# Four graph convolutions: order of the products at their start, and the layer norm taken into the loop over chunks

## Chip, cores and metric

One Trainium2 chip (trn2), one core. The metric is the device time of one execution in microseconds, the slowest core's (here the only one). Everything is fp32 in the part that matters.

## The reference, cut to what matters

The program is a chain of four graph networks over 3125 nodes with 64 features and 100000 edges. The change touches the second, four convolutions one after another:

```python
def transformer_conv(h, src, dst, Wq, bq, Wk, bk, Wv, bv, Ws, bs):
    q, k, v = h @ Wq + bq, h @ Wk + bk, h @ Wv + bv
    logits = sum(q[dst] * k[src], axis=-1) / sqrt(d)
    a = softmax of logits over the edges with the same dst
    return segment_sum(a * v[src], dst) + h @ Ws + bs

h = relu(layernorm(transformer_conv(x, ...), ln0_g, ln0_b))
for i in range(3):
    h = relu(layernorm(transformer_conv(h, ...) + h, ln_g[i], ln_b[i]))
```

The model around it gives `x = layernorm(x + h)` (no gain or offset) after the last one.

## The kernel before, in words

**Dense attention.** The nodes are padded to 25 chunks of 128 (NC = 25, NP = 3200). For a chunk of 128 destination nodes (partitions) the kernel computes the scores against all 3125 source nodes, adds the logarithm of the number of edges between each pair ("logs", one 128x3125 tile a chunk), and takes an ordinary softmax along the row. Chunk after chunk, `Softmax` (L897) holds the parts: VectorE's `vector_peak` (L1074) adds logs to a pair of score banks and takes the maximum, four pairs a chunk; `vector_neg` (L1095) turns the four maxima into a bias; ScalarE's `scalar_exp` (L1058) takes the exponential in two halves with its sum in `parts`; TensorE's `turn` (L1013) transposes seven groups of blocks into banks 4 to 6 of PSUM; ScalarE (`scalar_even`, L1053, groups 0, 2, 4, 6) and VectorE (`vector_odd`, L1103, groups 1, 3, 5) copy them to `esT`; `apply` (L1021) multiplies with the values `v` into bank 7, even blocks into its lower 64 partitions and odd ones into the upper 64. `vector_out` (L1108) copies bank 7 to `sums`, and `fold_sums` (L1041) adds the two halves for all chunks after the loop with 25 matmuls against `fold`.

**A layer** is `conv_phase` (L1129) in a phase of its own (L98, with a barrier of all engines at its end, L104). *Start:* SP loads 14 small weight tiles (L1160 to L1165), then the first three tiles of logs (L957); TensorE transposes `h` (L1177), VectorE copies it as a whole to `hT` (L1258); all queries (L1186), a whole copy by ScalarE (L1333), all keys (L1186 again), a whole copy (L1335), all values and skips (L1190), two whole copies by VectorE (L1261, L1262); only then the scores of chunks 0 and 1. *Loop over chunks:* the bodies at L1214 (TensorE), L1283 (VectorE) and L1349 (ScalarE); body c works on chunk c and on the scores of chunk c+2. TensorE's order is turn 0 1 2, look 0 1, apply 0 1, turn 3 4, apply 2, turn 5, apply 3, turn 6, look 2 3, apply 4 5 6, where look(b) is score pair b of chunk c+2 in banks 0 and 1 (b even) or 2 and 3 (b odd). *End:* `vector_mean` (L1119) scales by one over the sums, skips and old `h` are added, `norm_vector` (L749) with ScalarE's square root (L766), gain, offset and relu, all on tiles of 25 x 64 elements a partition (L1309 to L1324); in layer 3 a second norm (L1327, L1328).

**Layer 0** also makes the logs. GpSimd gathers two 128x3200 tiles of running counts for each chunk (`pool_counts`, L978; the second, `before`, has two buffers, so it waits for `counted`), VectorE subtracts them (`vector_counts`, L995), ScalarE takes the logarithm (`scalar_logs`, L1001), VectorE clamps it (`vector_logs`, L1007), SP stores it for layers 1 to 3 (L952). Its loop is unrolled; those of layers 1 to 3 are loops on the engines with three bodies, and waits in them are on register values.

All of it is tied by semaphores, and each engine's order is written out by hand. `Steps.do` (L70) is one VectorE instruction and a wait for its end.

## Time and profile before

| | us |
|---|---|
| median of 3 runs | 4346.35 (4343.77 to 4351.42) |
| the profiled execution's own time | 4343.04 |
| its span, first to last instruction | 4341.2 |
| TensorE busy | 2855.0 (66%) |
| VectorE busy | 2925.0 (67%) |
| ScalarE busy | 1237.4 (29%) |
| GpSimd busy | 1795.8 (41%) |
| mean granted TensorE clock | 0.803 |

All times come from one profiled execution. Engines are PE (TensorE), PEld (its weight loads), DVE (VectorE), ACT (ScalarE), POOL (GpSimd) and SP. A name such as `c_pa` is the tile `pa` of a convolution's phase, L1092 a line of the kernel. fp32 matmuls appear as two records each. Times in square brackets are the idle time ahead of an instruction, with what ended it. The four convolutions lie at 1304 to 2783 us of the span. The granted clock is a share of 2.4 GHz.

### The profile page before, as it was taken

Reading aid. Unit: us, or ns where it says so; the run is one execution under the profiler, and the core shown is the slowest. Engines: PE = TensorE matmul, PEld = TensorE weight load, DVE = VectorE, ACT = ScalarE, POOL = GpSimd, SP = SyncE. Lnnn points to the kernel's source line nnn. Section 1 sums busy time; section 2 is a strip of 40 time slices with the busy share of each in tenths; the row PEclk is TensorE's granted clock in tenths of the full one; section 3 lists DMA queues with packets and bytes.
Section 4 is the critical chain, followed back from the end, with each engine's and each line's share of the span. In section 5 each row is a group of like instructions: output and inputs, shape, how many; then the busy total and the mean of one; then the engine's idle time right before and its main releaser. Section 6 shows DMA issues by size and latency. Waiting matters only on the chain. (4 is left out here: it accounts for less than half of the span.)

```text
span 4341.2 us, 59280 instructions
## 1 busy us (share of the span) xinstructions
PE 2855.0 (66%) x19390; PEld 2081.3 (48%) x19390; DVE 2925.0 (67%) x4448; ACT 1237.4 (29%) x1942; POOL 1795.8 (41%) x1781
## 2 busy tenths in 40 slices
PE   1455565555533777699699699526676776673597
PEld 1233333333312544466466466315566665573365
DVE  8577777777334888466466466536777877784796
ACT  0111111111202677255255255101111111110384
POOL 6677777777621221000000000067777777762000
PEclk9877777777656889899799799656777777786698
DMA  5466667666404787244144144044656656551252
GB/s 194 95 168 170 175 170 176 169 172 173 92 10 182 304 324 303 77 161 148 60 164 148 46 176 149 1 75 87 116 110 122 115 112 120 114 108 38 90 205 82
DMA packets 736160, 596.76 MB, mean 137 GB/s; under 512 B 485079, under 2 KB 675348, under 8 KB 712524
## 3 DMA queue, kind: packets, MB, share of 16 engines
q1 hardware_dynamic: 462650, 389.91, 31.7%
q0 software_dynamic: 62080, 138.85, 11.3%
q10 hardware_dynamic: 211282, 66.03, 6.3%
q8 instruction: 92, 1.51, 0.1%
q14 instruction: 56, 0.46, 0.0%
HBM read 393.98 MB, written 200.61 MB: 137 GB/s over the span
## 5 line engine op out<-in xcount | busy, mean ns | idle before, releaser
L523 POOL DMA_INDIRECT ms_got_s<-table_src,ms_st_src x782 | 794.1, 1016 | 245.8 <-issue 236.2
L1613 POOL DMA_INDIRECT sh_got_s<-sheaf_src,sh_st_src x782 | 773.7, 989 | 243.3 <-issue 237.7
L1092 DVE CUSTOM_DVE_ANT_0 c_xs<-c_pa,c_logs 128x1024 f32<-128x1024 f32 (+1 forms) x400 | 379.1, 967 | 197.0 <-PE c_pa L1203 117.7
L126 POOL DMA_INDIRECT spread<-dst_tab,first_idx x25 | 24.3, 972 | 1133.2 <-DVEq L100 1125.9
L1036 PE MATMUL c_pa<-c_esT,c_v 128*64 128x128 f32 (+1 forms) x5000 | 400.8, 287 | 87.7 <-DVE c_esT L1106 61.2
L1795 PE MATMUL sh_pin<-ident,sh_term 128*128 128x128 f32 x3200 | 415.8, 297 | 21.9 <-DVEq L1711 21.9
L1795 PEld LDWEIGHTS sh_pin<-ident,sh_term 128*128 128x128 f32 x3200 | 413.5, 214 | 23.1 <-DVEq L1711 23.1
L1036 PEld LDWEIGHTS c_pa<-c_esT,c_v 128*64 128x64 f32 (+1 forms) x5000 | 278.6, 139 | 226.4 <-issue 119.8
L1203 PE MATMUL c_pa<-c_kT,c_q_st 64*128 64x512 f32 (+1 forms) x800 | 344.4, 552 | 43.3 <-DVE c_peaks L1092 27.8
L1018 PE MATMUL c_pa<-ident,c_xs 128*128 128x128 f32 x2500 | 370.6, 287 | 0.0
L653 PE MATMUL ms_pc<-ms_hot_l,ms_hot_x 128*125 128x256 bf16 (+1 forms) x1408 | 204.5, 305 | 199.3 <-DVE ms_hot_l L557 198.8
L1062 ACT ACTIVATE c_xs<-c_xs,c_neg 128x1536 f32<-128x1536 f32 x200 | 317.7, 1589 | 57.9 <-DVE c_neg L1101 57.7
L1206 PE MATMUL c_pa<-c_kT,c_q_st 64*128 64x512 f32 x600 | 327.1, 655 | 0.0
L653 PEld LDWEIGHTS ms_pc<-ms_hot_l,ms_hot_x 128*125 128x125 bf16 x1408 | 167.3, 176 | 327.7 <-issue 327.2
L574 DVE TENSOR_TENSOR ms_sums<-ms_pc,ms_sums 125x256 f32<-125x256 f32 x704 | 297.2, 422 | 27.7 <-DVE ms_run_max L598 9.6
L1056 ACT ACTIVATE c_esT<-c_pa 128x512 f32<-128x512 f32 (+1 forms) x400 | 204.1, 514 | 374.1 <-PE c_pa L1018 373.4
L1018 PEld LDWEIGHTS c_pa<-ident,c_xs 128*128 128x128 f32 x2500 | 276.6, 143 | 71.3 <-issue 71.0
L1106 DVE COPY c_esT<-c_pa 128x512 f32<-128x512 f32 x300 | 206.6, 689 | 135.0 <-PE c_pa L1018 134.7
L1811 PE MATMUL sh_pout<-ident,sh_run 128*128 128x128 f32 x400 | 87.5, 359 | 232.7 <-ACT sh_out_t L1874 232.7
L1706 DVE TENSOR_TENSOR sh_term<-sh_got_s,sh_pin 128x2048 f32<-128x2048 f32 x104 | 230.8, 2280 | 0.9
L1203 PEld LDWEIGHTS c_pa<-c_kT,c_q_st 64*128 64x128 f32 x800 | 139.7, 195 | 185.2 <-issue 135.2
L1726 DVE TENSOR_TENSOR_SCAN sh_run<-sh_cont,sh_run,sh_pin 128x512 f32<-128x512 f32 x100 | 128.0, 1280 | 106.9 <-PE sh_pin L1795 103.0
(373 smaller groups left out, 4948.0 us busy)
## 6 DMA issues: line engine op xcount, KB each, us to landing
c_logs<-logs SPq DMA_DIRECT2D x75, 1562.5 KB, 6.5
prefix<-ms_sums SPq DMA_DIRECT2D x44, 1792.0 KB
logs<-c_logs SPq DMA_DIRECT2D x25, 1562.5 KB, 7.4
at_logs<-logs SPq DMA_DIRECT2D x25, 1562.5 KB
runs<-ms_out_t ACTq DMA_DIRECT2D x200, 128.0 KB
sh_cont<-cont SPq DMA_DIRECT2D x100, 256.0 KB, 6.6
sums<-sh_out_t ACTq DMA_DIRECT2D x100, 256.0 KB
ms_seq<-in_dst_seq SPq DMA_DIRECT2D x200, 64.1 KB
```

The source lines that it names most:

```text
L523: pool.indirect_dma_start(got_s[u][:, i, q, :], None, dram["table_src"], bass.IndirectOffsetOnAxis(st_src[u][:, i, q:q + 1].bitcast(U32), ...
L574: dve.tensor_tensor(sums[u][:, at:at + 2, :], pc[j % 4][0:ND5 * HI, 2 * g:2 * g + 2, :], base.to_broadcast([ND5 * HI, 2, LOW]), ALU.add).t ...
L653: ins = pe.matmul(pc[j % 4][0:ND5 * HI, i:end, :], hot_x[k % 2][:, 4 * h + i, 0:ND5 * HI], hot_l[k % 2][:, 4 * h + i, :].rearrange("p (o n ...
L1018: ins = pe.transpose(self.pa[0:m, 4 + g % 3, P * j:P * j + P], self.xs[i % self.ring][:, P * k:P * k + m], ident)
L1036: ins = pe.matmul(self.pa[lo:lo + F, 7, 0:P], self.v[0:m, k, :], self.esT[0:m, k, :], start=(k < 2), stop=(k >= NC - 2), tile_position=(0, ...
L1062: act.activation(part, part, ACT.Exp, bias=self.neg[i % self.unroll][:, 0:1], accum_out=self.parts[:, ds(c * 2 + h, 1)]).then_inc(self.exp ...
L1092: dve.tensor_tensor_reduce(xs[:, lo:lo + m], scores(b, lo, m), logs[:, lo:lo + m], 1.0, -3e38, ALU.add, ALU.max, self.peaks[:, b:b + 1]).t ...
L1203: ins = pe.matmul(pa[:, 2 * (b % 2), 0:min(m, SW)], q[0:F, :], kT[0:F, lo:lo + min(m, SW)], start=True, stop=True, tile_position=(0, 0))
L1206: ins = pe.matmul(pa[:, 2 * (b % 2) + 1, 0:m - SW], q[F:P, :], kT[F:P, lo + SW:lo + m], start=True, stop=True, tile_position=(F, 0))
L1613: pool.indirect_dma_start(got_s[r][:, 4 * i + k, :], None, dram["sheaf_src"], bass.IndirectOffsetOnAxis(st_src[u][:, i, k:k + 1].bitcast(U ...
L1706: s.mark(dve.tensor_tensor(terms[k][:, :, :].rearrange("p t (a h) -> p t a h", a=4), got_s[r][:, :, 2 * H16 + H16 * b:2 * H16 + H16 * (b + ...
L1795: ins = pe.matmul(pin[j % 2][:, P * (i % 4):P * (i % 4) + P], term[:, 4 * i + 2 * k:4 * i + 2 * k + 2, :].rearrange("p t f -> p (t f)"), k ...
```

## The change

Four parts, all around `conv_phase`.

1. **Weights.** Two sets of weight tiles are allocated ahead of the node phase, and each phase loads the next layer's set with 12 small loads: the node phase layer 0's, layer l layer l+1's (behind the three loads of logs; in layer 0 ahead of its first store). Keys are 64 columns wide now instead of twice the same 64.
2. **Start.** Transposes, copies and products go bank by bank (512 nodes). The first query bank, then all key banks, even ones to the lower and odd ones to the upper 64 partitions; then the scores of chunks 0 and 1 with the other query banks, and the values and skips, between them. Old `h` is added to the skips when they are copied. GpSimd writes the row of ones.
3. **Loop.** ScalarE copies the sums of chunk c at the end of its body into a ring of three. TensorE folds chunk c-1 into bank 3 between look(3) and apply(4) of body c, and waits ahead of look(1) until VectorE has read the fold before. VectorE takes mean and variance of chunk c-1 at the end of its body (`join`, five instructions) and norm, gain, offset and relu of chunk c-2 between odd(5) and peak(2) (`finish`, three; in layer 3 six, and `settle`, one, for the second norm). GpSimd makes 1/sqrt(variance + eps) between the two (`root`, an addition and a power of -0.5).
4. **End.** Only the last two chunks' steps are left behind the loop.

```diff
@@ node_phase, sync
+            load_conv_weights(sp, io, keep["conv"][0], 0, weighted)
+            sp.wait_ge(weighted, 16 * CONV_LOADS)
@@ Softmax
-    def load(self, sp):
+    def load(self, sp, meanwhile=lambda: None):
...
+    def scalar_sums(self, act, c, i):
+        lo = P * (i % self.ring)
+        act.wait_ge(self.weighed, c + 1)
+        act.activation(self.sums[:, lo:lo + P], self.pa[:, 7, 0:P], ACT.Copy).then_inc(self.summed, 1)
@@ conv_phase, gpsimd
+            pool.memset(hT[F:AUG, :], 1.0).then_inc(blank, 1)
...
+            def root(n, i, k=0):
+                of, to = (last_moments[:, 1:2], last_rstd) if k else (moments[:, i % 3, 1:2], rstd[i % 3])
+                pool.wait_ge(last_known if k else spread_known, n)
+                known = last_variance if k else variance
+                pool.tensor_scalar(known[:, :], of, LN_EPS, None, ALU.add).then_inc(guarded, 1)
+                pool.wait_ge(guarded, n * 2 + (k - 1) if l == 3 else n)
+                pool.tensor_tensor(to[:, :], known[:, :], power[:, :], ALU.pow).then_inc(last_rooted if k else rooted, 1)
             if l == 0:
-                sm.pool_counts(pool, keep["upto"], keep["upto_before"])
+                sm.pool_counts(pool, keep["upto"], keep["upto_before"], lambda c: root(c - 6 + 1, c - 6) if c >= 6 else None)
@@ conv_phase, tensor
+            pe.wait_ge(blank, 2)
+            flipped(0)
+            q_product(0)
+            for g in range(NG):
+                lo, m = BANKS[g]
+                half = F * (g % 2)
+                flipped(g)
+                pe.matmul(pa[half:half + F, g, 0:m], weights["k"][:, :], hT[0:AUG, lo:lo + m], start=True, stop=True,
+                          tile_position=(0, half)).then_inc(k_made, 1)
...
+            first(0)
+            pe.wait_ge(k_even, 2)
+            first(1)
+            more_q(1)
+            more_q(2)
+            first(2)
+            more_q(3)
+            first(3)
+            more_q(4)
+            scores(1, 1, 0)
+            more_q(5)
+            more_q(6)
+            scores(1, 1, 1)
+            vs_product(0)
+            vs_product(1)
+            scores(1, 1, 2)
+            vs_product(2)
+            vs_product(3)
+            scores(1, 1, 3)
+            for g in (4, 5, 6):
+                vs_product(g)
+            pe.wait_ge(vs_out, NG)
+            pe.sem_inc(read_back, 1)
+
+            def fold(c, i):
+                pe.wait_ge(read_back, c + 1)
+                if type(c) is int and c + 3 >= NC:
+                    pe.wait_ge(sm.peaked, NC * NS)
+                pe.matmul(pa[:, 3, 0:F], sm.sums[:, P * (i % 3):P * (i % 3) + P], sm.fold[:, :], start=True, stop=True).then_inc(sm.folded, 1)
...
                 look(0)
+                if i:
+                    pe.wait_ge(read_back, c)
                 look(1)
...
                 look(3)
+                if i:
+                    fold(earlier(1), i - 1)
                 apply(4)
...
-            sm.fold_sums(pe)
+            pe.wait_ge(sm.summed, NC + 1)
+            fold(NC - 1, NC - 1)
@@ conv_phase, vector
+            def join(c, i, s):
+                a, m = joined[:, i % 3, :], moments[:, i % 3, :]
+                dve.wait_ge(sm.ready, 1)
+                dve.wait_ge(sm.exped, c * 2 + 2)
+                s.do(dve.tensor_scalar(den[:, :], sm.parts[:, ds(c * 2, 1)], sm.parts[:, ds(c * 2 + 1, 1)], 1e-30, ALU.add, ALU.max))
+                s.do(dve.reciprocal(den[:, :], den[:, :]))
+                dve.wait_ge(sm.folded, c + 1)
+                s.do(dve.scalar_tensor_tensor(a, pa[:, 3, 0:F], den[:, 0:1], chunk(res, c), ALU.mult, ALU.add))
+                dve.sem_inc(read_back, 1)
+                s.do(dve.bn_stats(stats[:, :], a))
+                dve.sem_inc(halved, 1)
+                dve.bn_aggr(m, stats[:, :]).then_inc(spread_known, 1)
+
+            def finish(c, i, s):
+                a, m = joined[:, i % 3, :], moments[:, i % 3, :]
+                dve.wait_ge(spread_known, c + 1)
+                s.do(dve.scalar_tensor_tensor(a, a, m[:, 0:1], weights["gain"][:, :], ALU.subtract, ALU.mult))
+                dve.wait_ge(rooted, c + 1)
+                s.do(dve.scalar_tensor_tensor(a, a, rstd[i % 3][:, 0:1], weights["offset"][:, :], ALU.mult, ALU.add))
+                if l < 3:
+                    s.mark(dve.tensor_scalar(chunk(keep["h"], c), a, 0.0, None, ALU.max))
+                    return
...
                 sm.vector_odd(dve, c, 5)
+                if i > 1:
+                    finish(earlier(2), i - 2, stage_steps(earlier(2), 0))
                 peak(2)
...
                 logs(1)
-                sm.vector_out(dve, c, i)
+                if i:
+                    join(earlier(1), i - 1, stage_steps(earlier(2), 1))
+                if l == 3 and i > 1:
+                    settle(earlier(2), stage_steps(earlier(2), 2))
                 if l == 0 and sm.has(c + 4):
                     sm.vector_counts(dve, c + 4)
...
@@ conv_phase, scalar
+            q_rows(0)
+            act.wait_ge(q_out, 1)
+            stage(0, 0)
+            for g in (0, 2, 4, 6):
+                lo, m = BANKS[g]
+                act.wait_ge(k_made, g + 1)
+                act.activation(kT[0:F, lo:lo + m], pa[0:F, g, 0:m], ACT.Copy).then_inc(k_even, 1)
+            stage(1, 1)
+            stage(2, 2)
             if l == 0:
                 for c in range(3):
                     sm.scalar_logs(act, c)
+            for g in range(1, NG):
+                q_rows(g)
...
                     sm.scalar_exp(act, c + 1, i + 1, 1)
+                sm.scalar_sums(act, c, i)
```

## Rows read from the trace of the kernel before

**Rows 1.** The page: busy us, share of the span and instructions, by engine.

```profile
PE 2855.0 (66%) x19390; PEld 2081.3 (48%) x19390; DVE 2925.0 (67%) x4448; ACT 1237.4 (29%) x1942; POOL 1795.8 (41%) x1781
```

**Rows 2.** Windows: busy us PE, PEld, DVE, ACT, POOL; clock, DMA, GB/s.

```profile
1422.00:1755.00 333.00, 256.00 (x2019) 166.80 (x2016) 277.98 (x375) 236.89 (x287) 62.46 (x39) 0.91 0.79 303
...
1852.50:1952.80 100.30, 100.30 (x893) 67.85 (x892) 63.20 (x141) 54.20 (x90) 0.00 (x0) 1.00 0.44 160
```

**Rows 3.** Timeline, ends of layers 0 and 3: start, us, what, [idle].

```profile
1762.42 5.79 PE L1044 MATMUL c_pa<-c_fold,c_sums 128*128 128x64 f32 x50 [0.38 <-DVE c_sums L1110]
...
1786.08 0.99 DVE L1324 TENSOR_SCALAR h<-c_xs 128x1600 f32<-128x1600 f32 x1
1788.26 4.80 PE L1177 MATMUL c_pa<-ident,h 128*64 128x128 f32 x25 [20.05 <-PEq L104]
...
2743.93 5.79 PE L1044 MATMUL c_pa<-c_fold,c_sums 128*128 128x64 f32 x50 [0.38 <-DVE c_sums L1110]
...
2783.51 5.50 PE L1424 MATMUL st_pt<-ident,x 128*64 128x128 f32 x25 [33.79 <-PEq L104]
```

**Rows 4.** Lines by form: count, busy us, mean ns; small operations.

```profile
L1117 DVE TENSOR_TENSOR c_fold<-ident 128x64 f32<-128x64 f32 x4 | 0.9, 224 | 0.1
...
L754 DVE TENSOR_TENSOR c_xs<-c_res,c_ln_mean 128x1600 f32<-128x1600 f32 x5 | 9.1, 1825 | 0.2
...
L236 POOL MEMSET su_shifts<- 128x512 f32 x1 | 0.5, 526 | 0.1
```

**Rows 5.** Timeline, start of layer 1.

```profile
1799.44 7.10 PE L1186 MATMUL c_pa<-c_esT,c_wq 128*128 128x512 f32 x14 [6.38 <-DMA c_offset<-in_L_gnn_ln_b]
...
1815.87 0.19 PEld L1186 LDWEIGHTS c_pa<-c_esT,c_wk 128*128 128x128 f32 x1 [0.24 <-issue]
...
1819.61 7.41 PE L1190 MATMUL c_pa<-c_wvs,c_esT 128*128 128x128 f32 x50 [2.93 <-ACT c_kT L1335]
...
1830.88 1.19 PE L1203 MATMUL c_pa<-c_kT,c_q_st 64*128 64x512 f32 x1 [3.87 <-DVE c_res L1262]
...
1842.08 1.29 PEld L1018 LDWEIGHTS c_pa<-ident,c_xs 128*128 128x128 f32 x12
```

**Rows 6.** Timeline, start of layer 0: GpSimd, VectorE, TensorE.

```profile
1305.17 0.94 POOL L985 DMA_INDIRECT c_logs<-prefix,upto  x1 [77.47 <-POOLq L104]
...
1361.90 6.73 DVE L999 TENSOR_TENSOR c_logs<-c_logs,c_before 128x3125 f32<-128x3125 f32 x2
...
1365.58 3.87 POOL L989 DMA_INDIRECT c_before<-prefix,upto_before  x1 [54.49 <-DVE c_logs L999]
...
1375.63 3.42 DVE L999 TENSOR_TENSOR c_logs<-c_logs,c_before 128x3125 f32<-128x3125 f32 x1 [7.00 <-DMA c_before<-prefix,upto_before]
...
1396.38 1.53 PE L1018 MATMUL c_pa<-ident,c_xs 128*128 128x128 f32 x12
```

**Rows 7.** Timeline, one chunk of layer 1's loop.

```profile
1952.46 0.16 DVE L1098 TENSOR_REDUCE c_neg<-c_peaks 128x1 f32<-128x4 f32 x1
...
1952.66 0.15 DVE L1101 TENSOR_SCALAR c_neg<-c_neg 128x1 f32<-128x1 f32 x1
...
1953.83 0.69 PE L1203 MATMUL c_pa<-c_kT,c_q_st 64*128 64x512 f32 x1
...
1955.75 1.09 PE L1036 MATMUL c_pa<-c_esT,c_v 128*64 128x128 f32 x16
...
1961.09 1.22 DVE L1092 CUSTOM_DVE_ANT_0 c_xs<-c_pa,c_logs 128x1024 f32<-128x1024 f32 x1 [1.19 <-PE c_pa L1203]
...
1962.39 1.29 PEld L1018 LDWEIGHTS c_pa<-ident,c_xs 128*128 128x128 f32 x12 [0.17 <-issue]
```

**Rows 8.** Layer 0's loop, VectorE: lines with counts, timeline, waits.

```profile
L999 DVE TENSOR_TENSOR c_logs<-c_logs,c_before 128x3125 f32<-128x3125 f32 x21 | 71.6, 3409 | 6.3 <-DMA c_before<-prefix,upto_before 6.2
...
1560.44 0.28 DVE L1110 COPY c_sums<-c_pa 128x128 f32<-128x128 f32 x1
...
DVE c_xs L1092 <- PE c_pa L1203: 33.3, 22, 2.8
```

More of the change, by code:

```diff
@@ L909, in __init__ @@
         self.v = ph.sb("v", [P, NC, F])
-        self.sums = ph.sb("sums", [P, NP])
+        self.sums = ph.sb("sums", [P, NP if whole else ring * P])
         self.fold = ph.sb("fold", [P, F])
-        self.parts, self.den = ph.sb("parts", [P, 2 * NC]), ph.sb("den", [P, NC])
+        self.parts = ph.sb("parts", [P, 2 * NC])
+        if whole:
+            self.den = ph.sb("den_all", [P, NC])
         self.peaks = ph.sb("peaks", [P, NS])
@@ L976, in load, with pool_counts @@
                 again(c % n)
-    def pool_counts(self, pool, upto, before):
+    def pool_counts(self, pool, upto, before, after):
         def gather(c):
@@ L1139, in conv_phase @@
-        mid, square, agg = (t[:, 0:NC * F].rearrange("p (c f) -> p c f", f=F) for t in sm.xs)
-        w = norm_scratch(ph, mid, square)
+        sm = Softmax(nc, ph, dram, l, ring=3, buffers=3, unroll=3, ahead=2, counts=(l == 0), whole=False)
+        joined, scaled = ph.sb("joined", [P, 3, F]), ph.sb("scaled", [P, F])
+        den, stats, moments = ph.sb("den", [P, 1]), ph.sb("stats", [P, 6]), ph.sb("moments", [P, 3, 2])
+        variance, last_variance, power = (ph.sb(n, [P, 1]) for n in ("variance", "last_variance", "power"))
@@ new lines, in conv_phase, with loop @@
+        block = ph.block()
+        h = keep["x"] if l == 0 else keep["h"]
+        BANKS = [(SW * b, min(SW, NP - SW * b)) for b in range(NG)]
+        Q_BANK = {0: 7, 1: 4, 2: 5, 3: 6, 4: 7, 5: 4, 6: 5}
+        VS_BANK = (6, 7, 4, 5, 6, 7, 4)
+        def loop(eng, body):
+            if l == 0:
+                for c in range(NC):
+                    body(c, c, lambda back, c=c: c - back)
+                return
+            for c in range(2):
+                body(c, c, lambda back, c=c: c - back)
+            turns = (NC - 5) // 3
+            with eng.Fori(0, turns) as it:
+                for i in range(2, 5):
+                    body(it * 3 + i, i, lambda back, i=i: it * 3 + (i - back))
+            for c in range(3 * turns + 2, NC):
+                body(c, c, lambda back, c=c: c - back)
@@ new lines, in _ @@
+            if l == 0:
+                sm.pool_counts(pool, keep["upto"], keep["upto_before"], lambda c: root(c - 6 + 1, c - 6) if c >= 6 else None)
+                for n in range(NC - 6, NC):
+                    root(n + 1, n)
+            else:
+                pool.reg_mov(turn, 1)
+                root(1, 0)
+                with pool.Fori(0, (NC - 1) // 3):
+                    for i in range(3):
+                        now = pool.snap(turn)
+                        pool.wait_ge(blank, 1)
+                        if l == 3:
+                            root(now, i, 1)
+                        pool.reg_add(turn, turn, 1)
+                        then = pool.snap(turn)
+                        pool.wait_ge(blank, 1)
+                        root(then, i + 1)
+                if l == 3:
+                    root(NC, NC - 1, 1)
@@ L1188, in _, with flipped @@
-            pe.wait_ge(acted, 2)
-            for c in range(NC):
-                ins = pe.matmul(flat[:, P * c:P * c + P], hT[:, P * c:P * c + P], wvs[:, :], start=True, stop=True)
-            ins.then_inc(mm, 1)
-            pe.wait_ge(copied, 2)
+            for g in range(NG):
+                for k, m in GROUPS[g]:
+                    ins = pe.transpose(flat[0:F, P * k:P * k + P], h[:, k, :], keep["ident"][:, :])
+                ins.then_inc(turned, 1)
+            def flipped(g):
+                pe.wait_ge(flipped_odd if g % 2 else flipped_even, g // 2 + 1)
@@ new lines, in q_product, with more_q @@
+            def q_product(g):
+                lo, m = BANKS[g]
+                pe.matmul(pa[:, Q_BANK[g], 0:m], weights["q"][:, :], hT[0:AUG, lo:lo + m], start=True, stop=True).then_inc(q_made, 1)
+            def more_q(g):
+                if g in (1, 3):
+                    pe.wait_ge(k_even, 3 if g == 1 else 4)
+                elif g == 2:
+                    pe.wait_ge(k_odd, 3)
+                else:
+                    pe.wait_ge(q_out, {4: 1, 5: 2, 6: 3}[g])
+                q_product(g)
@@ new lines, in vs_product @@
+            def vs_product(g):
+                if g < 4:
+                    pe.wait_ge(q_out, g + 4)
+                else:
+                    pe.wait_ge(vs_out, g - 3)
+                for j, (k, m) in enumerate(GROUPS[g]):
+                    ins = pe.matmul(pa[:, VS_BANK[g], P * j:P * j + P], hT[0:AUG, P * k:P * k + P], weights["vs"][:, :],
+                                    start=True, stop=True)
+                ins.then_inc(vs_made, 1)
+            pe.wait_ge(blank, 2)
+            flipped(0)
```

206 lines of the change are left out of this document (120 added, 86 removed).

## The prediction

> **What bounds the kernel now.** The page's busy times come first: TensorE 66% and VectorE 67% of the span [rows 1], so neither is the bound throughout, and the question is which stretch has which limit. The view by windows answers it for the convolutions [rows 2]. In layer 1's loop (ten chunks in 100.3 us, 10.03 us each) TensorE is busy all the time at full clock, 2.4 GHz, and VectorE 63.2 us, 6.3 a chunk. In layer 0's loop VectorE is busy 278 of 333 us, TensorE 256 at a mean clock of 0.91, and DMA 0.79: a ring of dependent steps rather than one engine.
>
> Then the timeline at the seams. Here all engines wait for one another. **End of a layer** [rows 3]: from the first fold (1762.42; the last copy of sums lies 0.4 ahead of it) to the next layer's first transpose (1788.26) 25.8 us pass, 26.2 with the copy: the 25 folds take 5.79, then VectorE runs whole-tile operations (1.82 us each [rows 4]) one after another; `h` is done at 1787.07, and 1.2 us are the change of phase. Layer 3's end takes 2743.93 to 2783.51, 40.0 us with the copy, for its second norm; layers 1 and 2 take layer 0's plus the addition of `h`, 28.0. **Start of layers 1 to 3** [rows 5]: first transpose 1788.26, queries 1799.44 (they wait for the weights), keys and values behind whole-tile copies, first scores 1830.88, first transposes of the loop 1842.08: 53.8 us. **Start of layer 0** [rows 6]: the first transposes of the loop are at 1396.38, 91.2 us after the first gather's issue at 1305.17, because the counts start only at 1361.90, behind all products, though their gathers had long been issued; the third count waits again for a gather that counts(0) releases, until 1375.63.
>
> **Part 1, the ends.** Nearly all of the norm goes into the loop. Left behind the last chunk: ScalarE's copy of sums 0.3 us, one fold 0.23 (5.79 over 25), VectorE's join and finish, GpSimd's two operations. VectorE prices: a 128x64 operation 0.224 [rows 4]; a dependent pair of 128x1 ones starts 0.20 apart [rows 7]. No row shows bn_stats or bn_aggr, so I take the pair's 0.20 and up. So three of join (0.25, 0.25, 0.2), two of finish (0.25, 0.2), GpSimd 2 x 0.3, below its memset of 512 elements at 0.526 [rows 4], since no row shows pow there; six hops of about 0.15 (my estimate from 1.2 for the change of phase), and 1.2. That is 4.2 us. Bounds: 3 and, if pow costs a gather's 0.94 or more, 7. Gains: layer 0 26.2 - 4.2 = **22**; layers 1 and 2 **24** each; layer 3, with four more small operations and two of GpSimd (6.3), **34**. Together -104. ScalarE's square root and its table load go too; they are hidden today.
>
> **Part 2, starts of layers 1 to 3.** Weights are already there, so nothing waits for a DMA; SP issues 12 instead of 14 small loads, behind the three loads of logs instead of ahead of them, so logs come sooner. In the node phase 12 more issues lie on a SP that has nothing else to do. GpSimd's memset of one row of 3200 elements is 3.2 us by its 512 in 0.526 [rows 4], covered by the 4.8 us of transposes. Then per layer: transposes 4.8 (still half clock at first, as now); query bank 0 and keys 0.86 a bank of 512 (two records 0.43 apart at full clock [rows 5]), 6.2; then, up to the loop, eight score blocks 6.4 (two pairs take 1.92 in the loop, 1953.83 to 1955.75 [rows 7]), the other queries 4.5, values and skips 7.4 (x50 [rows 5]), 18.3, plus 2.5 for hops and the last copy. 31.8 against 53.8: **-22** each, -66. VectorE's part of it, less than two chunks of the loop (6.3 each) and 14 copies of 256 elements (0.4 each, between 0.224 for 64 and 1.82 for 1600), lies beside. If TensorE stays at 1.2 GHz through the products it is -14; with no hops -25.
>
> **Part 3, start of layer 0.** The gathers start 3.2 us later (memset, then issue). A lone gather took 1365.58 to 1375.63, 10 us [rows 6]; the first pair I take at 12, so counts(0) at 1320 instead of 1361.9 (bounds: 1316 as a single gather's, 1330 if it has to wait for all five). Its release of the next gather gives counts(2) at 1334 instead of 1375.6. From there to the first turn 20.8 us now, and 9 more as queries and values share the stretch: about 1364 against 1396.4. A later gather wait of some 5 us is half gone: **-35**; bounds -20 and -45.
>
> **Part 4, layer 0's loop.** The ring runs: counts, ScalarE's logarithms and copy, TensorE's apply, turn and score, peak, neg, half a log pass, sums, counts [rows 8]. Counts, 21 in the window, stand once in a turn of it. Join takes the place of the 0.28 us copy just ahead of counts: five operations, 1.15 us, +0.87 on the ring. Finish (0.7 us) stands before peak(2), where VectorE waits for scores (33.3 us in 22 waits, up to 2.8): nothing. A mean clock of 0.91 [rows 2] says that TensorE is at 1.2 GHz in parts, after waits, and longer waits may add to them. 21 x 0.87 = 18, plus 4 for this: **+22**; bounds 0 (the gather was last) and +50 (TensorE's 3 us on the ring doubled in most chunks). Gathers and GpSimd's roots share a queue; the root of chunk c-6 is ready when gather(c) is issued, and the next gather has its peak to wait for anyway: nothing, while that holds.
>
> **Part 5, loops of layers 1 to 3.** TensorE is the bound, so its fold is paid: 0.23 plus a gap of 0.17 at a change of kind of matmul, as ahead of a turn [rows 7]: 0.40 x 72 = **+29**; bounds 0.23 (+17) and 0.8 (+58). VectorE gains eight steps less the copy of sums: 6.3 + 1.55 = 7.9 us (layer 3 some 9) of 10.4. Join ends near 1954.1, when odd(1)'s group has just been turned (1953.8); odd(1) then ends at 1954.8, and the applies that want it start at 1955.75. Finish fits in the 1.19 us ahead of peak(2) [rows 7]. The new wait of look(1) for join's read of bank 3 is met at 1953.7; TensorE gets there at 1954.8, half way between 1953.83 and 1955.75. Behind that wait stands all of TensorE's chunk, so this is the one to fear. ScalarE's sums wait for the last apply (1962.4), and its next copy waits for the turn behind that anyway.
>
> On the price of many small tiles the rows show 0.224 for 64 elements against 1.82 for 1600 [rows 4], that is 0.224 a chunk against 0.073. Eight small steps in 97 chunks are 155 us of VectorE's time at 0.20 each, where the whole-tile ends took it 4 x 20. With VectorE the bound everywhere the change would so lose 75 us; with 10.03 - 6.32 = 3.7 us of VectorE idle in each chunk of three layers [rows 2] it costs only layer 0's ring, and I go by that. The Trainium skill (VectorE: DVE Perf Modes, section on the TRN2 errata) speaks against the change here: each instruction from SBUF pays a fixed extra latency, so tiles should hold 512 elements or more. By that rule the whole loss would be due, which is rival 4's side.
>
> **Sum.** -104 - 66 - 35 + 22 + 29 = -154, from the profiled execution's own 4343.0 (span 4341.2): 4189. The median of the runs shown is 3.3 higher: **4192**. A change within 0.2% (9 us) can't be told from none.
>
> **Rivals.**
> 1. The small steps cost more than the rows say (waits on register values inside the loop, layer 3's VectorE full, more slow-clock chunks in layer 0): +25 in layer 0 and +30 in layers 1 to 3. For it: 1.19 us is little room, and layer 3's finish has six steps. 4247; chance 0.20.
> 2. Products between scores don't overlap, or TensorE stays cold: starts save 8 less in each of layers 1 to 3 and 10 less in layer 0. 4226; 0.08.
> 3. The starts go better and folds hide in gaps: 4192 - 35 = 4157; 0.07.
> 4. **Slower.** VectorE becomes the bound of every chunk and TensorE waits at look(1) for join. Place: join's third step, against the 1954.8 above. The point from which it decides: savings at the seams are 205 us, so 97 chunks must lose 2.1 us each; VectorE needs 12.1 us a chunk once its eight steps take 0.76 each (6.0 + 8 x 0.76) instead of 0.2. At 3 us a chunk 291 - 205 = +86: 4432. For it: as above, and waits on register values ahead of each step. Against it: the neg pair, 0.20 apart in this same kind of loop [rows 7]. 0.04.
> 5. GpSimd's roots come late. They share its queue with the gathers, whose issue takes 0.94 [rows 6] and up to 3.87. A root has some 6 us from join (1954) to the finish that wants it (1960). Only if it takes 11 does finish wait 5: in layer 0 and the ends 125 + 20, so 4337; in every layer also the other 72 chunks, 360 more, 4697 and slower. 0.02 for each.
> That the change doesn't do what it says isn't seen in the diff; rival 2 is the near form.
>
> **Numbers.** Forecast 0.57; rivals as above, in all 1. Faster: 0.57 + 0.20 + 0.08 + 0.07 + 0.02, less 0.01 left for no change: 0.93; slower 0.04 + 0.02. The range takes in rivals 1 to 3 and most of the bounds: 4145 to 4260.
>
> **What would show it.** Between the last apply of a layer and the next layer's transposes 4 to 5 us (6 to 7 in layer 3). First turn of layer 1 some 32 us after its first transpose. Counts(0) some 16 us after layer 0's start. Period 10.4 in layers 1 to 3 with TensorE still busy throughout, near 16 in layer 0. Wrong would be: a wait of TensorE for join, turns over 38 us after the start, or a period over 11.

## The result, and the profile after

The changed kernel took **4191.99 us**, the median of 4 runs (4189.56 to 4204.39), beside 4348.89 for the kernel before in the same runs (4343.77 to 4357.92). The ratio is **0.9643**, 95% interval 0.9617 to 0.9668: 157 us or 3.6% faster. The prediction said 4192.0 (4145 to 4260), faster with 0.93. Its total was right; several of its terms were not, and the sections below say which.

One thing first, or the table can't be read: the profiled execution after is the slowest of the four (own time 4204.39, span 4202.6), and all it has above the others lies in layer 0's loop. The same kernel run again gave 4191.57 (4187.15 to 4195.04, 5 runs; ratio 0.9646, 0.9633 to 0.9659), and its profiled execution (4187.15, span 4185.3) stands in the table as "again".

The stages, read off the timelines. *Start*: a layer's first transpose of `h` to the loop's first transpose. *Loop*: from there to the end of the last apply. *End*: from there to the next phase's first transpose. *Period*: mean distance of VectorE's neg over 15 chunks. *Predicted change* is the recorded term, for layer 0's start and loop with its 35 split into 32 and 2.5.

| us | before | predicted change | after | again | change, after / again |
|---|---|---|---|---|---|
| layer 0 start | 91.8 | -32 | 71.2 | 71.0 | -21 |
| layer 0 loop | 365.7 | +22 - 2.5 | 386.1 | 365.1 | +20 / -1 |
| layer 0 end | 26.2 | -22 | 9.7 | 9.7 | -17 |
| layers 1 to 3 starts | 163.1 | -66 | 84.9 | 84.6 | -78 |
| layers 1 to 3 loops | 733.4 | +29 | 763.2 | 763.2 | +30 |
| layers 1 to 3 ends | 98.7 | -82 | 21.9 | 21.9 | -77 |
| period, layer 0 | 15.0 | 16 | 16.9 | 15.5 | |
| period, layers 1 to 3 | 10.03 | 10.4 | 10.39 | 10.39 | |

The stages add up to 142 us less (163 in "again"), the span fell by 139 (156). The rest lies ahead of them: layer 0's first transpose comes at 1307.56 (1310.79 in "again"), at 1304.54 before, and the node phase ahead of it starts that late already (1196.1, 1199.2 and 1202.0), where nothing was changed.

The page, busy times by engine, where [rows 1] stood:

```profile
PE 2857.8 (68%) x19390; PEld 2080.7 (50%) x19390; DVE 2985.7 (71%) x5199; ACT 1265.4 (30%) x2083; POOL 1946.8 (46%) x2039
```

VectorE is 61 us busier with 751 instructions more, and TensorE as busy as before. The windows of layer 0's loop and of layer 1's, to be read against [rows 2]:

```profile
1416.00:1745.00 329.00, 260.81 (x1817) 167.30 (x1818) 282.27 (x479) 222.17 (x281) 117.21 (x76) 0.84 0.75 284
1850.00:1950.00 100.00, 100.00 (x881) 68.45 (x880) 74.96 (x206) 54.55 (x96) 7.09 (x18) 1.00 0.41 147
```

Layer 1: TensorE is busy 100 of 100 us at full clock, as before, and VectorE 7.5 us in each 10 where it had 6.3: the bound has not moved. The same stretch of layer 0 in the execution "again":

```profile
1416.00:1735.00 319.00, 243.69 (x1913) 158.22 (x1911) 292.18 (x502) 226.60 (x290) 120.06 (x80) 0.94 0.78 299
```

The granted clock is 0.94 against 0.84. In "again" most chunks take 15.1 and 15.6 us in turn; in the profiled execution after, ten in a row take 17.1. I call these two gaits. Both are this kernel.

**Ends.** Timeline behind the last chunk of layer 0, and the last two rows behind layer 1, against [rows 3]:

```profile
1764.89 0.28 ACT L1126 ACTIVATE c_sums<-c_pa 128x128 f32<-128x128 f32 x1 [1.28 <-PE c_pa L1043]
1765.22 0.43 PE L1348 MATMUL c_pa<-c_fold,c_sums 128*128 128x64 f32 x2 [0.37 <-ACT c_sums L1126]
...
1768.38 0.31 POOL L1232 TENSOR_SCALAR c_variance<-c_moments 128x1 f32<-128x1 f32 x1 [2.05 <-DVE c_moments L1466]
1768.77 0.57 POOL L1234 TENSOR_TENSOR c_rstd<-c_variance,c_power 128x1 f32<-128x1 f32 x1
1769.77 0.20 DVE L1475 TENSOR_SCALAR h<-c_joined 128x64 f32<-128x64 f32 x1
...
1774.51 0.82 PE L1260 MATMUL c_pa<-ident,h 128*64 128x128 f32 x3 [8.85 <-PEq L104]
...
2062.01 0.20 DVE L1475 TENSOR_SCALAR h<-c_joined 128x64 f32<-128x64 f32 x1
...
2063.18 1.03 PE L1260 MATMUL c_pa<-ident,h 128*64 128x128 f32 x4 [5.68 <-PEq L104]
```

Copy of sums 0.28, one fold 0.43, a root of 0.31 and 0.57; the last `h` ends 5.1 us after the copy starts. Then 4.5 us pass in which no engine computes: the change of phase, taken at 1.2. Behind layer 1 it is 1.0.

The instructions of the sequencers show who comes last. At the end of a phase each engine has a DRAIN (L100) ahead of the barrier. GpSimd's, behind layer 0 after, behind layer 1 after, and behind layer 0 before:

```profile
L100 POOLq DRAIN  x1: 4777/4777/4777, 1768.7 to 1768.7; - x1
...
L100 POOLq DRAIN  x1: 548/548/548, 2061.1 to 2061.1; - x1
...
L100 POOLq DRAIN  x1: 19267/19267/19267, 1708.7 to 1708.7; - x1
```

After, it starts at 1768.7 with GpSimd's last root and is over at 1773.5, 3.5 us behind the end of the last `h`; the others wait for it. Before, it took 19.3 us, but from 1708.7 on, and nobody waited, since `h` was done at 1787.07. Layer 0's is the only phase of the four with gathers on GpSimd; whether they are the reason, no run shows.

**Start of layer 1**, against [rows 5]: keys, the values of two groups, the loop's first transposes.

```profile
1779.91 3.01 PE L1296 MATMUL c_pa<-c_esT,conv_wk 65*64 65x512 f32 x14
...
1793.60 2.05 PE L1285 MATMUL c_pa<-conv_wvs,c_esT 65*128 65x128 f32 x16
...
1802.23 1.09 PE L1025 MATMUL c_pa<-ident,c_xs 128*128 128x128 f32 x4 [0.98 <-DVE c_res L1420]
```

**Start of layer 0**, against [rows 6]: VectorE, then TensorE, then ScalarE.

```profile
1323.20 3.42 DVE L1006 TENSOR_TENSOR c_logs<-c_logs,c_before 128x3125 f32<-128x3125 f32 x1 [7.00 <-DMA c_before<-prefix,upto_before]
1331.43 3.42 DVE L1006 TENSOR_TENSOR c_logs<-c_logs,c_before 128x3125 f32<-128x3125 f32 x1 [4.81 <-DMA c_before<-prefix,upto_before]
1339.09 3.42 DVE L1006 TENSOR_TENSOR c_logs<-c_logs,c_before 128x3125 f32<-128x3125 f32 x1 [4.25 <-DMA c_before<-prefix,upto_before]
1342.42 6.87 DVE L1018 SCALAR_TENSOR_TENSOR c_logs<-c_logs 128x1536 f32<-128x1536 f32 x4
1349.32 1.22 DVE L1099 CUSTOM_DVE_ANT_0 c_xs<-c_pa,c_logs 128x1024 f32<-128x1024 f32 x1
...
1359.55 1.23 DVE L1099 CUSTOM_DVE_ANT_0 c_xs<-c_pa,c_logs 128x1024 f32<-128x1024 f32 x1 [3.42 <-PE c_pa L1311]
```

```profile
1317.49 1.98 PE L1268 MATMUL c_pa<-c_esT,conv_wq 65*128 65x512 f32 x4
1350.70 1.19 PE L1308 MATMUL c_pa<-c_kT,c_q_st 64*128 64x512 f32 x1 [31.23 <-DVE c_peaks L1099]
...
1378.77 1.51 PE L1025 MATMUL c_pa<-ident,c_xs 128*128 128x128 f32 x6 [0.78 <-DVE c_res L1422]
```

```profile
1342.54 3.09 ACT L1012 ACTIVATE c_logs<-c_logs,c_tiny 128x1536 f32<-128x1536 f32 x2 [4.57 <-DVE c_logs L1006]
1345.53 1.06 ACT L1536 ACTIVATE c_qT<-c_pa 128x512 f32<-128x512 f32 x2
```

Counts(0) starts 15.6 us after the layer's first transpose, as predicted ("some 16"). But see who waits for whom from there. TensorE's queue has the third score pair of chunk 0 ahead of four query banks and all values. That pair needs a bank which VectorE's first peak frees, and VectorE's queue has three counts and four halves of logs (6.87 us) ahead of that peak. So TensorE stands for 31 us with products left to do, until the first peak is over at 1350.5. (ScalarE has the logarithms of three chunks ahead of its query copies, and copies at 1345.53 what TensorE had made at 1317.5; here the peak comes later still.) When TensorE comes back its products cost double (values 3.78 us for two groups, 2.05 in layer 1), and VectorE waits 3.4 us for a score.

**One chunk of layer 3's loop**, the one with the most small steps, against [rows 7]:

```profile
2472.84 0.43 PE L1348 MATMUL c_pa<-c_fold,c_sums 128*128 128x64 f32 x2
...
2473.31 1.22 DVE L1099 CUSTOM_DVE_ANT_0 c_xs<-c_pa,c_logs 128x1024 f32<-128x1024 f32 x1
...
2475.75 0.28 DVE L1462 SCALAR_TENSOR_TENSOR c_joined<-c_pa,c_den,c_res 128x64 f32<-128x64 f32 x1 [0.17 <-DVE c_den L1460]
...
2477.01 0.59 PE L1308 MATMUL c_pa<-c_kT,c_q_st 64*128 64x512 f32 x1
```

The fold is there (0.43, of which 0.36 are its cost by the period). Peak(2) stands directly behind finish, with no idle time left ahead of it (1.19 before), and join's read of bank 3 (2475.75, 0.28) is done 1 us before look(1) (2477.01) writes there. TensorE's waits in layer 0's loop, for VectorE's copies (groups 1, 3, 5) and for ScalarE's, total, times and longest:

```profile
PE c_pa L1043 <- DVE c_esT L1113: 54.9, 19, 3.2
PE c_pa L1043 <- ACT c_esT L1063: 12.4, 19, 1.3
```

### The profile page after: what moved, and what is told of

The parts are those of the page before. It is cut to its first block and busy times, and to the rows that moved or that the text cites. A ratio compares the mean times of both kernels' runs of the same rounds, so it can differ in the third digit from the quotient of the medians.

```text
span 4202.6 us, 61591 instructions
## 1 busy us (share of the span) xinstructions
PE 2857.8 (68%) x19390; PEld 2080.7 (50%) x19390; DVE 2985.7 (71%) x5199; ACT 1265.4 (30%) x2083; POOL 1946.8 (46%) x2039
## 5 line engine op out<-in xcount | busy, mean ns | idle before, releaser
L1232 POOL TENSOR_SCALAR c_variance<-c_moments 128x1 f32<-128x1 f32 x100 | 82.3, 823 | 686.1 <-DVE c_moments L1466 686.0
L1025 PE MATMUL c_pa<-ident,c_xs 128*128 128x128 f32 x2500 | 385.3, 295 | 3.7 <-DVE c_res L1420 2.9
L1025 PEld LDWEIGHTS c_pa<-ident,c_xs 128*128 128x128 f32 x2500 | 288.3, 147 | 77.4 <-issue 77.1
```

The lines of the kernel that those rows point to most:

```text
L1025: ins = pe.transpose(self.pa[0:m, 4 + g % 3, P * j:P * j + P], self.xs[i % self.ring][:, P * k:P * k + m], ident)
```

## The experiments

All medians are of runs beside the kernel before on the same chip; the stages are those of the profiled execution. Two more kernels ran once each, for their profiles (e6 4196.22, e7 4207.46).

| kernel | us | ratio, 95% | L0 start / loop / end | period L0 |
|---|---|---|---|---|
| e0_again | 4191.57 | 0.9646, 0.9633 to 0.9659 | 71.0 / 365.1 / 9.7 | 15.50 |
| e1_start_only | 4234.85 | 0.9740, 0.9724 to 0.9756 | 70.9 / 351.6 / 26.3 | 14.84 |
| e2_join_late | 4235.98 | 0.9746, 0.9733 to 0.9760 | 70.8 / 411.4 / 9.7 | 17.76 |
| e3_l0_start | 4177.89 | 0.9611, 0.9597 to 0.9625 | 47.4 / 385.1 / 9.7 | 15.65 |
| e4_sums_vector | 4205.98 | 0.9690, 0.9664 to 0.9717 | 71.0 / 384.8 / 10.9 | 16.41 |
| e5_keys_apart | 4191.71 | 0.9655, 0.9634 to 0.9676 | 71.5 / 365.1 / 9.7 | 15.50 |
| e8_act_first | 4186.77 | 0.9635, 0.9621 to 0.9648 | 70.8 / 368.4 / 9.7 | 15.77 |
| e9_odd_first | 4178.09 | 0.9606, 0.9593 to 0.9619 | 71.1 / 351.1 / 9.7 | 14.82 |
| e10_best | 4161.93 | 0.9573, 0.9560 to 0.9586 | 46.0 / 361.5 / 9.7 | 14.88 |
| e11_best_five | 4151.11 | 0.9549, 0.9535 to 0.9564 | 46.0 / 358.3 / 9.0 | 14.61 |

**The same kernel again.** No edit.

> The changed kernel once more, unedited. Theory (the profiled execution after was an outlier inside layer 0): the median is 4190 to 4195 again, and in a profiled execution near that time layers 1 to 3 take what they took (869.95 us from first transpose of layer 1 to the phase behind the convolutions) while layer 0 takes some 10 us less than 466.95. Rival (the extra is spread over the kernel, as a clock or a memory effect would spread it): the period of 10.39 us in layers 1 to 3 is shorter too.

As the theory had it, layers 1 to 3 are the same within 0.2 us. Layer 0 is 21 shorter, where some 10 were expected.

**The starts alone.**

```diff
-                if i:
-                    fold(earlier(1), i - 1)
...
-                if i:
-                    join(earlier(1), i - 1, stage_steps(earlier(2), 1))
...
+                sm.vector_out(dve, c, i)
...
+            sm.vector_mean(dve, s, agg)
+            norm_vector(dve, s, w, 1, res[:, :, :], agg)
```

> The new starts (weights ahead, keys first) with the old loops and the old ends: sums by VectorE, no fold in the loop, mean and norm over whole tiles behind the loop. By the stages of the profile the starts are worth 26 us in each of layers 1 to 3 and 21 in layer 0, so some 99 less than the kernel before: 4250 (4244 to 4256). The period of layers 1 to 3 is 10.03 again, that of layer 0 about 1.1 less than after. Ends and loops together are then worth 4250 - 4192 = 58 (82 in ends of layers 1 to 3 and layer 0's 17, less 26 for folds and 20 for layer 0's joins). Rival (starts and ends overlap, so that with the old end the weights' loads or the change of phase are hidden anyway): over 4265 or under 4235.

4234.85, 111 less than before, 9 below the lower end expected and just under the rival's bound of 4235. The starts, and the periods of layers 1 to 3, came as said; what came on top is layer 0's loop, 14 us shorter than before with nothing in it changed. By these two profiled executions the start thus gave layer 0 35 us in all, 21 ahead of the first turn and 14 behind it. It also moved 5 us each way in layers 1 to 3: their loops are 738.1 (733.4 before) and their ends 93.4 (98.7), as old `h` is added earlier. The rest of the change is worth 4234.85 - 4191.57 = 43: ends 88 (layer by layer 17, 20, 20, 32, from this kernel), folds 25 against it, which leaves 20 for join and finish in layer 0. This 20 is what is left of medians and profiles together, not a measured stage.

**Join behind counts.**

```diff
                 sm.vector_odd(dve, c, 1)
+                if l == 0 and i > 1:
+                    join(earlier(2), i - 2, stage_steps(earlier(3), 1))
                 peak(0)
```

> In layer 0 the join of a chunk goes behind the counts and the next chunk's odd(1), just ahead of peak(0), instead of ahead of the counts. Theory (the ring of counts, logarithms, scores and peaks sets the period, and join's 1.1 us stands on it): the period falls by 0.5 to 1.1, the kernel by 10 to 22 us. Rival (VectorE's own queue is the ring, so the same work in another order costs the same): within 3 us. Second rival: TensorE's look(1) then waits for join, and it is slower by up to 20.

44 us slower than the kernel after: the second rival's direction, and twice what it allowed. TensorE's waits, and one of them in the timeline, with GpSimd's root:

```profile
PE c_pa L1308 <- DVEq L1463: 89.2, 18, 5.2
```

```profile
1542.11 0.28 DVE L1462 SCALAR_TENSOR_TENSOR c_joined<-c_pa,c_den,c_res 128x64 f32<-128x64 f32 x1
...
1542.50 0.28 PEld L1308 LDWEIGHTS c_pa<-c_kT,c_q_st 64*128 64x128 f32 x1 [5.89 <-DVEq L1463]
...
1543.18 0.23 POOL L1232 TENSOR_SCALAR c_variance<-c_moments 128x1 f32<-128x1 f32 x1 [4.54 <-DVE c_moments L1466]
```

TensorE stands at look(1) for join's read of bank 3 (DVEq L1463 is the release behind it), 5 us in each of 18 chunks, and comes back at half clock (1.22 us a score block instead of 0.69). This is the wait that the prediction named as the one to fear, made real by moving join 4 us.

**Layer 0's products ahead of its counts.**

```diff
+            if l == 0:
+                for g in range(1, NG):
+                    more_q(g)
+                for g in range(NG):
+                    vs_product(g)
...
-            if l == 0:
-                for c in range(3):
-                    sm.scalar_logs(act, c)
             for g in range(1, NG):
                 q_rows(g)
```

> Only layer 0's start: all queries and values are made ahead of the scores that wait for counts, ScalarE's query copies stand ahead of its logarithms, and the first chunk's logs and peaks stand ahead of counts(2). Theory (layer 0's start saved 21 instead of 30 since products, values and counts stood one behind the other in the queues, and TensorE was cold after 31 us of waiting): peaks of chunk 0 some 10 us earlier (1340 instead of 1349), the gather that they release too, and VectorE gets to the loop 15 to 20 us earlier; kernel 4192 - 12 to 20. Rival (the gathers set the pace through layer 0, so an earlier start is given back within some turns): less than 5 us gained.

VectorE's order goes with it: values, counts(1), then the logs and peaks of chunk 0, and only then counts(2). 13.7 us gained, within the theory's range. The first peak came at 1339.82 for 1340, and the start fell by 24, to 47.4. In the profiled execution the loop gave 20 of these back; its gait differs from "again", so by the profile alone it can't be split. In e10 below, with a start of 46.0, the loop is 10 longer than in e9.

**Sums back on VectorE.**

```diff
-                sm.scalar_sums(act, c, i)
...
+                sm.vector_sums(dve, c, i)
                 if i:
                     join(earlier(1), i - 1, stage_steps(earlier(2), 1))
```

> The changed kernel with the copy of sums back on VectorE, ahead of join. Theory (as in the prediction: TensorE bounds layers 1 to 3, VectorE stands on layer 0's ring): period 10.39 unchanged in layers 1 to 3, since join's read of bank 3 then ends some 1.2 us after the last apply and look(1) comes 2.0 after it; layer 0 costs 0.28 x 21 = 6 us more; kernel 4192 + 6 (0 to 12). Rival (join falls behind look(1)): period over 10.5, kernel + 10 to 40.

Slower by 14 (ratio 0.9690 against 0.9646, which is 19), above the theory's 12; the rival's sign, a period over 10.5 in layers 1 to 3, did not come. Layers 1 to 3 kept 10.39, and their ends grew by some 0.9 each; layer 0 took it. 0.28 us x 21 is 6, so it cost more than its own length: the profiled loop is partly in the slow gait (a mean period of 16.4). Whether the copy brings that gait on is open.

**Keys one half after the other.**

```diff
+        KEYS = (0, 2, 4, 6, 1, 3, 5)
...
-            for g in range(NG):
+            for g in KEYS:
```

> Keys' seven products in the order of banks 0, 2, 4, 6, 1, 3, 5 instead of 0 to 6, nothing else. Even banks go to columns 0 to 63 of TensorE, odd ones to 64 to 127. Theory (neighbours in different halves of the columns run at the same time, which is why seven banks took 3.0 us where 6.0 were predicted): the fourteen matmuls take 5.5 to 6 us, the starts of layers 1 to 3 are 2.5 to 3 us longer each, layer 0's is not (it waits for gathers); kernel + 8. Rival (a product of 64 columns simply costs half of one of 128): they still take 3.0 to 3.4 us and nothing changes.

```profile
1761.70 4.56 PE L1297 MATMUL c_pa<-c_esT,conv_wk 65*64 65x512 f32 x14
```

4.56 us against 3.01, and the starts of layers 1 to 3 are 1.6, 1.6 and 2.5 longer. So neighbours in different halves of the columns do run together. If only one pair of banks overlaps, seven banks cost 5.4 - 0.86 = 4.5 us by the full-width price, and that is what they took. The loss is about half of what was expected, and the whole time doesn't show it (4191.71).

**A longer end of layer 0.**

```diff
+            if l == 0:
+                for n in range(2):
+                    dve.tensor_copy(sm.xs[0][:, 0:NC * F], res[:, :, :].rearrange("p c f -> p (c f)")).then_inc(finished, 1)
+                    dve.wait_ge(finished, n + 1)
```

> Two whole-tile copies by VectorE (128x1600, together some 3 us) behind the last chunk's finish in layer 0 alone; their result is used by nothing. After, 4.5 us passed from the last h to layer 1's first transpose, where 1.1 pass behind layers 1 and 2. Theory (another engine is late, by something that starts when its own work of the phase ends, so that the wait is absolute): the next layer starts at the same distance from the last apply, 9.7 us, or little more, and the change of phase shrinks to some 1.5. Rival (the change itself takes 4.5 from the last engine's arrival): 12.7 us from the last apply.

```profile
1757.16 0.43 PE L1348 MATMUL c_pa<-c_fold,c_sums 128*128 128x64 f32 x2 [0.37 <-ACT c_sums L1126]
...
1761.83 2.02 DVE L1525 COPY c_xs<-c_res 128x1600 f32<-128x1600 f32 x2
...
1766.46 0.82 PE L1260 MATMUL c_pa<-ident,h 128*64 128x128 f32 x3 [8.86 <-PEq L104]
```

```profile
L100 POOLq DRAIN  x1: 4779/4779/4779, 1760.7 to 1760.7; - x1
```

VectorE worked 2 us longer, and the end stayed 9.7: TensorE's first transpose comes 9.3 us after the fold's start, with or without. The 4.5 us are no price of the barrier or of VectorE. Another engine is late by a time that starts with its own last work, and the trace names it: GpSimd's DRAIN starts with its last root and takes 4.78 us in both kernels. TensorE's first transpose comes 1.0 us behind its end.

**More small steps.** Four in layer 1, eight in layer 2.

```diff
+            MORE = {1: 4, 2: 8}.get(l, 0)
...
+                    for n in range(MORE):
+                        s.do(dve.tensor_copy(scaled[:, :], a))
```

> Finish gets small steps more, each waiting for the one before it, ahead of peak(2): four in layer 1, eight in layer 2, none in layers 0 and 3. A dependent 128x64 step starts some 0.35 us after the one before it. Theory (VectorE has 10.39 less 7.5 us, and what it idles ahead of the peaks can be used up before TensorE waits): layer 1 (1.4 us more) keeps the period of 10.39; layer 2 (2.8 us more) is at the edge, 10.4 to 11.2. Rival (peak(2) has only 0.33 us to spare, and what is later than that goes on the path): layer 1 11.4, layer 2 12.8.

Periods 10.40, 10.97 and, in layer 3, 10.39, as the theory had it. Layer 2: TensorE's wait, and the timeline.

```profile
PE c_pa L1308 <- DVEq L1464: 4.6, 18, 0.6
```

```profile
2203.84 1.79 DVE L1478 COPY c_scaled<-c_joined 128x64 f32<-128x64 f32 x8
...
2205.92 1.22 DVE L1099 CUSTOM_DVE_ANT_0 c_xs<-c_pa,c_logs 128x1024 f32<-128x1024 f32 x1 [0.28 <-DVE c_scaled L1478]
...
2208.83 0.18 PEld L1308 LDWEIGHTS c_pa<-c_kT,c_q_st 64*128 64x128 f32 x1 [1.15 <-DVEq L1464]
```

Here VectorE's read of bank 3 ends at 2208.72 and TensorE's look(1) starts at 2208.83, behind it. Eight steps took 1.79 us, not 2.8; peak(2), neg and join moved with them, and TensorE stood at look(1) for up to 0.6 us. 1.79 less the 0.57 by which the period grew: VectorE had **1.2 us** to give, and the change left that over.

**Layer 0's queues in another order.** First ScalarE, then VectorE too:

```diff
+                sm.scalar_even(act, c, 2)
...
+                    stage(c + 3, i + 3)
                 if l == 0 and sm.has(c + 3):
                     sm.scalar_logs(act, c + 3)
-                sm.scalar_even(act, c, 2)
...
-                    stage(c + 3, i + 3)
```

> Layer 0's loop: ScalarE copies group 2 and stages the queries ahead of its two logarithms instead of behind them, for which it otherwise waits some 3.9 us idle; the logarithms start when counts are done as before. Theory (the ring goes counts, logarithms 3.1, copy of group 2, apply, turn, score, peak(2), sums, join, counts; the copy is 0.9 us of it with the staging): the period falls by 0.5 to 0.9 and the kernel by 8 to 18 us. Rival (TensorE's wait for odd(1) behind the counts is the one that ends last): under 4 us.

```diff
+                if l == 0 and sm.has(c + 1):
+                    sm.vector_odd(dve, c + 1, 1)
                 if l == 0 and sm.has(c + 4):
                     sm.vector_counts(dve, c + 4)
```

> As the kernel before it, and VectorE copies group 1 of the next chunk ahead of the counts instead of behind them, so that TensorE, which stood 2.9 us for it, goes on with apply(1), turn(3), turn(4) and apply(2) while counts run. Theory (with ring and TensorE's wait shortened, VectorE's own 13.5 us a chunk bound layer 0): period 14.2 to 14.8, kernel 4192 - 18 to 28, and TensorE's clock in the loop is higher. Rival (counts 0.69 later moves the whole ring as much as it saves): as the kernel before it, or up to 10 slower.

ScalarE's alone is unclear: 4.8 us, overlapping intervals, and a profiled loop that is no shorter. Both together are 13.5 faster by the medians, 17 by the ratios, a little less than the 18 expected. TensorE's waits and the window:

```profile
PE c_pa L1043 <- ACT c_esT L1063: 47.6, 21, 2.4
PE c_pa L1043 <- DVE c_esT L1113: 8.4, 16, 1.8
```

```profile
1400.00:1725.00 325.00, 269.02 (x2038) 186.13 (x2036) 304.59 (x531) 242.91 (x306) 91.13 (x82) 0.87 0.80 308
```

The wait for group 1's copy fell from 54.9 us in the profile after (60.0 in "again") to 8.4, that for ScalarE's rose to 47.6, and VectorE is busy 305 of 325 us. With waits of VectorE for TensorE of 7 us in all, VectorE is the bound of layer 0 now, and no longer the ring. The granted clock fell rather than rose (0.87 where "again" has 0.94), which speaks against that part of the expectation.

**All of it, and group 5 to ScalarE.**

```diff
+                     by_scalar=(0, 2, 4, 5, 6) if l == 0 else (0, 2, 4, 6), by_vector=(1, 3) if l == 0 else (1, 3, 5))
```

The first kernel joins the edits of e3 and e9, and puts GpSimd's two memsets of layer 0 behind its first pair of gathers.

> Layer 0's start and loop of the two kernels that gained most, together (products and values ahead of the scores that wait; ScalarE's copy of group 2 and VectorE's copy of group 1 ahead of logarithms and counts), and GpSimd's memsets of layer 0 behind its first gather pair. Theory (start and loop are two places, and the loop is now bound by VectorE, 305 of 325 us, not by gathers): start 3 shorter again, loop near 351, kernel 4164 (4158 to 4170), that is 14 below either alone. Rival (with an earlier start the gathers set the pace, so that only one of the two gains is had): 4172 to 4178.

> As the kernel before it, and in layer 0 the copy of group 5 goes from VectorE (0.69 us of some 14) to ScalarE (0.6, busy 243 of 325). Theory (VectorE is the bound of layer 0's loop): period 0.4 to 0.7 less, kernel 9 to 15 below the one before. Rival (ScalarE's exponentials wait behind it and TensorE's waits for ScalarE, 47.6 us in 21 chunks, grow): no gain, or up to 10 slower.

4161.93, then **4151.11**: 40 us (1%) below the kernel after and 195 below before. Both times came within their theory's numbers, but not all their parts: e10's loop was expected near 351 and took 361.5, so part of the earlier start was given back, and e11's period fell by 0.27 (14.88 to 14.61) for 0.4 to 0.7. The intervals of their two ratios overlap a little. Window of e11's layer 0 loop:

```profile
1375.00:1700.00 325.00, 275.78 (x2045) 189.40 (x2041) 296.73 (x505) 253.42 (x330) 79.57 (x82) 0.86 0.83 320
```

## Why the prediction was right, and where it was not

**Part 1, ends: -93 for -104.** Right in kind, but the ends left are longer in every layer: 9.7, 6.5, 6.1 and 9.3 us for 4.2, 4.2, 4.2 and 6.3. (The terms listed for the 4.2 add up to 4.4, and 5 of the 93 came with the starts, by e1.) Eleven small VectorE steps and two roots behind the last apply run one after another, since finish(23) waits for its root and stands ahead of join(24): 5.1 us from the copy of sums to the end of `h`, where 3.0 were reckoned without the change of phase. And layer 0's change of phase took 4.5, not 1.2. The prediction read 1.2 from an end in which VectorE came last, by far; GpSimd's DRAIN of 19.3 us had ended 59 us ahead of `h` there. In the new end GpSimd's last root stands just ahead of the last `h`, and its DRAIN of 4.8 us is on the path. It is the error to learn from: the price of a meeting of all engines, read where one comes late, says nothing of the others.

**Part 2, starts of layers 1 to 3: -78 for -66.** Right in kind. By [rows 5] 6.4 of the 26 us in a layer are the wait for weights; no run takes the parts of the new start asunder. Mis-sized in keys (with query bank 0, 4.0 us for 6.2) and values (6.4 for 7.4; 7.41 was the row of before). The keys alone were costed at 5.4 in a row (6.25 banks at 0.86); they go to alternate halves of the columns and overlap. With the halves meeting only once they took 4.56 (e5), as changed 3.01. The Trainium skill (TensorEngine Tiling (Array Packing), section Overview) says that an array cut into tiles of 64 columns gains up to twice. The trace agrees: 3.01 us are 1.8 times faster than the 5.4 reckoned in a row, and 1.5 times faster than the 4.56 of e5.

**Part 3, start of layer 0: -35 for -35, by another way.** Counts(0) was right to half a microsecond. The first turn was 12 us later than reckoned, 2 of them at counts(2): the 30 from there on were put together from 20.8 and "9 more" for products, where the queues made it 39.7. The step that failed is "queries and values share the stretch": most of them stood in TensorE's queue behind a score that waited 31 us for the first peak, and ran at half clock behind it. e3, which puts them ahead, took 24 us off the start. What was missed there came back in the loop, 14 us instead of the 2.5 allowed (e1). Both errors had the same size; that the sum holds is luck.

**Part 4, layer 0's loop: +20 for +22.** Join costs the ring (counts, logarithms, scores, peaks, join, counts) 1.35 us less the 0.28 of the copy, and the loop shows +13.5 in "again" and +34.5 in the profiled execution, against e1; by the medians 20. The sum is right as a mean; the 4 us in it for the clock are in neither gait. "Roots cost nothing" and "finish nothing" are borne out by rows: every root is ready before finish asks, and behind finish VectorE still waits for the score, if only by some 0.2 us in most chunks. That the ring, and not VectorE as such, sets the period is shown by e9: the same work in another order, 13.5 us less.

**Part 5, loops of layers 1 to 3: +30 for +29.** The period came to 10.39 for 10.4, the fold to 0.36 for 0.40. Folds are 25 of the 30; the other 5 came with the starts (e1), which the prediction left out. The room on VectorE was said to be little, but enough; e7 gives it as 1.2 us.

**Rivals.** Rival 1 did not come in layers 1 to 3: layer 3's VectorE has no idle time ahead of peak(2) and the period is the same. Its extra for slow-clock chunks in layer 0 did come in one execution, the profiled one after. Rival 2 is wrong for layers 1 to 3 and half true in layer 0, where TensorE did stay at half clock (a mean granted clock of 0.57 over the start). Rival 3 is half true: the starts of layers 1 to 3 went better by 12, the folds did not hide. Rival 4's mechanism is real, place and all: e2 and e7 bring it about, by moving join 4 us or by filling VectorE by more than 1.2. Rival 5 did not come: a root took up to 4.0 us beside the counts and was ready 5.5 to 6.3 us before finish wanted it.

**The rule against small tiles.** The Trainium skill (VectorE: DVE Perf Modes, section on the TRN2 errata) says that each instruction from SBUF pays a fixed extra latency. The trace agrees: 0.224 us for 64 elements and 1.825 for 1600 [rows 4] leave some 0.16 of the small one fixed, by my estimate. In layers 1 to 3 the loss of it fell in time that VectorE had; in layer 0 VectorE had the time too, but the steps stand on the ring.

## What to carry to other kernels

Whole-tile work behind a loop is worth moving into it where the loop's bound is another engine; measure the room first, by adding steps until the period moves. Then look less at the added steps' length than at what they stand in front of in their queue, since 1.3 us of join cost nothing, 20 us or 64 us with its place. A price read at a meeting of engines where one comes late may hide a longer one of another engine: list the last work of each, and what it still does behind it.

## What the runs showed of the hardware

GpSimd's add of 128x1 takes 0.22 us alone and 2.6 to 3.3 us while VectorE subtracts two tiles of 3125 elements (counts, 3.42 us). In "again" this is so for all 20 adds that meet counts, and each ends 0.1 us behind them. The row is from "again"; in e2, where the roots come behind the counts, the same instruction took 0.23 (its row stands there).

```profile
1524.27 3.34 POOL L1232 TENSOR_SCALAR c_variance<-c_moments 128x1 f32<-128x1 f32 x1 [0.61 <-DVE c_moments L1466]
```

The Trainium skill (SBUF — State Buffer, section SBUF: two separate sides) says that VectorE with two SBUF inputs and GpSimd exclude one another at a shared port for a whole instruction; the trace agrees, by these ends. Here it is harmless, as finish comes later still.

Layer 0's loop has two gaits in the same kernel: 15.1 to 15.6 us a chunk, or 17.1 for ten chunks on end, with granted clocks of 0.94 and 0.84 over the windows shown. They differ by 21 us in the whole, which is more than most of the edits here, and a single profile can't tell an edit from the other gait. What tips it was not found.

GpSimd's DRAIN at the end of a phase took 19.3 us in layer 0 of the kernel before and 19.0 in e1, where it follows its last gather; 4.8 after and in e6, with six roots in between; and 0.55 in layers 1 and 2, with roots alone. So the change of phase takes 4.5 us after VectorE's last step behind layer 0, and 1.0 behind layers 1 and 2.
